# A recurrent step whose four products are each computed as two halves of 64 outputs

**Profiler page.** One profiled execution on the slowest core, in us unless ns is written; L12 is line 12 of the kernel. 1 busy time (PEld: TensorE's weight loads), 2 busy tenths in 40 slices (PEclk: granted clock), 3 DMA queues, 4 the chain that ended last, 5 costly groups with the idle time before them and its releaser, 6 DMA issues.

```text
span 569.5 us, 12902 instructions
## 1 busy us (share of the span) xinstructions
PE 559.7 (98%) x4670; PEld 500.2 (88%) x4670; DVE 305.8 (54%) x1709; ACT 256.2 (45%) x1159; POOL 88.9 (16%) x107
## 2 busy tenths in 40 slices
PE   9999999999999999999999999999999999999996
PEld 6777888788889988899999989999989999898785
DVE  2443455444655555566555665565555665652533
ACT  1333333335435455354544554445544555454551
POOL 3000000500051001500051003200141005205101
PEclk9999999999999999999999999999999999999998
DMA  8000000000000000000000000000000000000000
GB/s 339 8 2 1 2 1 2 2 1 2 1 2 1 6 1 2 1 2 5 2 2 1 2 6 2 2 2 6 2 2 1 2 6 2 1 6 1 0 2 9
DMA packets 2367, 6.26 MB, mean 11 GB/s; under 512 B 384, under 2 KB 1792, under 8 KB 2048
## 3 DMA queue, kind: packets, MB, share of 16 engines
q1 hardware_dynamic: 2304, 5.45, 2.6%
HBM read 4.92 MB, written 0.52 MB: 10 GB/s over the span
## 4 chain that ended last, share of the span: by engine, by line
PE 97%; ACT 1%; DVE 1%; issue 0%; POOL 0%; DVEq 0%
PE b L541 36%; PE bk_r L541 28%; PE bk_h L541 18%; PE bk_z L541 11%; PE b L544 4%; ACT p_t L934 0%; DVE nmax L1189 0%; ACT gf L949 0%; POOL rs L1361 0%; ACT p_e L921 0%; ACT xn_f L945 0%; DVE base L1303 0%; ACT ge L876 0%; DVE xn L1223 0%; DVE x L1213 0%
## 5 line engine op out<-in xcount | busy, mean ns | idle before, releaser
L846 ACT ACTIVATE tr<-bk_r 128x4 f32<-128x4 f32 x256 | 44.2, 173 | 148.0 <-PE bk_r L541 147.3
L987 DVE SCALAR_TENSOR_TENSOR g_in<-tr,hist 128x4 f32<-128x4 f32 x256 | 43.2, 169 | 99.1 <-ACT tr L846 96.6
L541 PE MATMUL bk_z<-hist,u_half 128*128 128x4 f32 x512 | 93.3, 253 | 0.0
L541 PE MATMUL bk_r<-kept,u_half 128*128 128x4 f32 x510 | 92.3, 252 | 0.0
L851 ACT ACTIVATE th<-bk_h 128x4 f32<-128x4 f32 x256 | 44.3, 173 | 105.8 <-PE bk_h L541 105.0
L541 PEld LDWEIGHTS bk_h<-g_in,u_half 128*128 128x128 f32 x512 | 77.7, 190 | 15.3 <-DVE g_in L987 2.2
L541 PE MATMUL bk_h<-idle 128*128 128x384 bf16 (+5 forms) x454 | 90.8, 301 | 0.0
L541 PEld LDWEIGHTS bk_r<-new,u_half 128*128 128x128 f32 x510 | 77.3, 190 | 14.6
L994 DVE SCALAR_TENSOR_TENSOR new<-tz,th 128x4 f32<-128x4 f32 x256 | 42.0, 164 | 82.9 <-ACT th L851 79.9
L541 PE MATMUL bk_h<-g_in,u_half 128*128 128x4 f32 x512 | 79.8, 226 | 0.2 <-DVE g_in L987 0.2
L541 PE MATMUL bk_r<-new,u_half 128*128 128x4 f32 x510 | 79.0, 225 | 0.0
(11 more groups left out here) (198 smaller groups left out, 884.4 us busy)
## 6 DMA issues: line engine op xcount, KB each, us to landing
ffn_sb<-ffn SPq DMA_DIRECT2D x1, 1986.0 KB, 11.6
mix_sb<-mix SPq DMA_DIRECT2D x1, 1416.0 KB, 7.3
rec_sb<-rec SPq DMA_DIRECT2D x1, 576.0 KB, 3.3
out<-fin SPq DMA_DIRECT2D x8, 64.0 KB, 1.5
x_sb<-xT SPq DMA_DIRECT2D x1, 448.0 KB, 4.4
cst_sb<-cst SPq DMA_DIRECT2D x1, 234.0 KB, 3.8
cst_sb<-cst SPq DMA_DIRECT2D x1, 64.0 KB, 3.4
x_sb<-xT SPq DMA_DIRECT2D x1, 64.0 KB, 3.1
```

The costliest lines, as they stand in the source:

```text
L541: return pe.matmul(o, w, r, start=start, stop=stop, skip_group_check=True)
L846: act.activation(tr[:, t % 2, :], at(bk_r, t), ACT.Tanh, scale=0.5).then_inc(R["r_act"], 1)
L987: dve.scalar_tensor_tensor(g_in[:, t % 2, :], tr[:, t % 2, :], 1.0, h_of(t - 1), ALU.add, ALU.mult).then_inc(R["g_ready"], 1)
```

**Old kernel.**

| | before |
|---|---|
| median of 2 runs | 571.23 us |
| the profiled execution, its time / its span | 571.35 us / 569.5 us |
| granted TensorE clock, mean | 0.997 |
| PE / weight load / DVE / ACT, busy share | 98% / 88% / 54% / 45% |
| first and last `tr` of the 256 steps, start | 9.3 us and 483.6 us |
| `tr` of two neighbouring steps with filler alone ahead of `g_in`, start | 60.17 us and 61.87 us |
| `tr` of two steps in the mixed stretch: end of the first's `g_in`, start of the next `tr` | 300.16 us and 301.56 us |
| `g_in` group of products: matmuls, loads | 512, 512 (two passes in each of 256 steps) |

**Computes.**

```python
def step(h, xs):                       # h: 4 x 128, U_*: 128 x 128
    xzt, xrt, xht = xs
    z = jax.nn.sigmoid(xzt + h @ U_z + vz)
    r = jax.nn.sigmoid(xrt + h @ U_r + vr)
    hh = jnp.tanh(xht + r * h @ U + vh)
    h_new = (1.0 - z) * h + z * hh
    return (h_new, h_new)
...
x = x + attn(gru(cond, x))             # attn here: mean over all earlier steps
x = x + ffn(moe(x, cond))              # in blocks of 32 steps, 128 rows each
```

**Patch.** Each of the four recurrent products is issued as two products of 64 outputs each: the first with weight columns 0 to 63 into partitions 0 to 63 of the bank, the second with columns 64 to 127 into partitions 64 to 127. The filler's weights shrink from 128 to 64 columns, on partitions 0 to 63 of the bank; its moving columns stay. The background products, the seeding of the banks and the tables of places keep their 128 columns and their order.

```diff
+            def halves(o, w, r):
+
+                mm(o[0:P // 2], w[:, 0:P // 2], r, start=False)
+                return mm(o[P // 2:P], w[:, P // 2:P], r, start=False)
+
             def filler(bk, n):
                 while n > 0:
-                    mm(bk[:, P:P + min(n, 3 * P)], idle[:, 0:P], idle[:, 0:min(n, 3 * P)], start=False)
+                    mm(bk[0:P // 2, P:P + min(n, 3 * P)], idle[:, 0:P // 2], idle[:, 0:min(n, 3 * P)], start=False)
                     n -= 3 * P
...
-                        mm(at(bk_r, t), u_half[:, 3, :], kept[:, t % 2, :], start=False)
+                        halves(at(bk_r, t), u_half[:, 3, :], kept[:, t % 2, :])
...
-                        mm(at(bk_r, t), u_half[:, 1, :], new[:, t % 2, :], start=False).then_inc(R["r_acc"], 1)
+                        halves(at(bk_r, t), u_half[:, 1, :], new[:, t % 2, :]).then_inc(R["r_acc"], 1)
...
-                        mm(at(bk_r, t), u_half[:, 1, :], h_of(-1), start=False).then_inc(R["r_acc"], 1)
-                    mm(at(bk_z, t), u_half[:, 0, :], h_of(t - 1), start=False).then_inc(R["z_acc"], 1)
+                        halves(at(bk_r, t), u_half[:, 1, :], h_of(-1)).then_inc(R["r_acc"], 1)
+                    halves(at(bk_z, t), u_half[:, 0, :], h_of(t - 1)).then_inc(R["z_acc"], 1)
...
-                    mm(at(bk_h, t), u_half[:, 2, :], g_in[:, t % 2, :], start=False).then_inc(R["h_acc"], 1)
+                    halves(at(bk_h, t), u_half[:, 2, :], g_in[:, t % 2, :]).then_inc(R["h_acc"], 1)
```

**Estimate beforehand.** The prediction took TensorE, filled by weight loads, to bound the kernel: 571 us plus about 10 for split products and about 25 for shape changes gave 606 us, range 545 to 650 us.

**After the run.** The edit cost 1.8% of the run time.

The changed kernel takes 581.82 us (581.71 to 581.93, two runs) against 571.23 us: a ratio of 1.0185 with a 95% interval of 1.0151 to 1.0219. It is slower by 10.6 us. The profiled execution spans 580.0 us, where the one before spans 569.5 us.

The account below looks back on a forecast made before the run.

Parts of the forecast that it names:

- TensorE sets the end, and all four products of a step count, as its queue has no slack: Recurrent loop: the chain runs through TensorE for 97% of the span, so added time counts in all 1,024 products.
- Four narrow passes take the 0.22 us of two wide ones, and 0 to 0.03 us more for each product: Recurrent products: loads cost by columns, so splitting adds only issue cost, 0 to 30 us over 1,024 products.
- strongest way to the other side: Recurrent products: halves load side by side, giving back 56 us; about 515 or 545 us; faster by over 2% 0.25.
- Where a product of 64 columns meets one of 128, the array empties and the load ahead is lost: Gaps with background: if the array must empty between shapes, part of 0.24 us overlap is lost, twice in each of 298.
- 0.05 us for each of 596 changes, 30 us: Shape changes beside background products: estimated cost of each and their total, bounded by 143 us.
- The filler shrinks in columns that nobody waits for, and gains nothing: Filler between recurrent products: its cut in columns was claimed to bring no gain.

**Why the forecast of 606 us was wrong.**

The kernel became slower, as forecast, but by 10.6 us and not by 35. The main cause of the slowdown was named: a split product of 64 columns beside a background product of 128 loses the load that ran ahead, and the gaps with background (a gap is the stretch from one `tr` or `th` to the next) grew by 20.5 us. The sum left out a gain that eats most of it: the halves run side by side, and the gaps with filler alone became 16.1 us shorter.

- *TensorE sets the end, and all four products of a step count, as its queue has no slack.* Right beside background, where the product's load waits for TensorE (0.14 us behind `g_in` or `new` on average before, 0.27 us after). Wrong where filler stands alone: in all 190 such gaps, before the change and after it, that load starts 0.05 us after `g_in` or `new` is there, and the first gap of the kernel before, which holds neither filler nor background, takes 0.85 us like the rest (0.856 us). TensorE is not waited for there, and only the one product that closes the gap counts; the chain's 95% on TensorE includes filler that delays nothing. The forecast went by the product's matmul, which follows the filler directly, and not by its load.
- *Four narrow passes take the 0.22 us of two wide ones, and 0 to 0.03 us more for each product.* This step failed. It counted the halves one after the other; they lie on different columns of the array, and run beside each other. Where filler alone stands between the products, the step fell from 1.70 to 1.51 us, and 190 such gaps gave back 16.1 us. Over all 511 gaps, the time from the closing product's first load to the next `tr` or `th` fell by 34.7 us, where the sum had about 10 us more. With both halves on the same 64 columns, and the clock still full, the step took 1.75 us, which is near what the forecast had costed. The forecast named this parallel run as its strongest way to the other side and gave it the smaller chance.
- *Where a product of 64 columns meets one of 128, the array empties and the load ahead is lost.* Right in the lost load, and this is the main cause of the slowdown: behind background the product's first load came 109 ns ahead of its matmul, and comes 2 ns ahead now, and the gaps with background grew by 0.069 us each, 20.5 us in 298, although the products in them are the faster ones. With every product but the transposes in halves, no such meeting was left in most gaps and the kernel took 524.39 us; with halves kept only where no background is near, the gaps with background returned to 0.974 us and the kernel took 564.59 us. With the products whole and only the filler narrow, a gap with filler alone took 1.09 us in place of 0.85 while the clock was full.
- *0.05 us for each of 596 changes, 30 us.* Too small, and the sum then put 25 us in for the 30 that had been worked out. The wait of the product's load behind `g_in` or `new` grew by 36.7 us in the 298 gaps with background, 0.12 us for a pair of changes, and by 42.9 us in all gaps. A pair costs 0.106 us where only the filler's width was put back beside halves, and 0.24 us beside whole products. The loss before the recurrent product is the larger one: from the start of the last background matmul to that of the product's first, 112 ns became 205 ns (medians over the steps); from the product to the background, 112 ns became 129 ns.
- *The filler shrinks in columns that nobody waits for, and gains nothing.* Wrong: with 128 columns back in the filler alone, the kernel took 598.66 us, 17 us more than with the narrow filler. The width had to fit the halves.

That the kernel became slower at all is in part luck for the forecast: its sum had a small loss in place of the products' gain, and the 42.9 us of waits came out only a little above the 34.7 us gained. The rest of the 10.6 us lies outside the gaps, 2.1 us of it behind the last `th`.

The Trainium skill, in TensorEngine Tiling (Array Packing), Key Properties, says that a change of the tiling mode drains TensorE, and that different tiles can load weights and multiply in parallel. The traces agree with both: 205 ns in place of 112 ns at the change of shape, and passes 7 ns apart on different columns against 58 ns on the same.

How the gap's loss splits between the wait for emptying and the load that can't be made ahead was not tried apart.

**What to carry to other kernels.**

Splitting a product with few moving columns over the columns of the array makes its loads run side by side, which here is worth 0.085 us for each half step that waits for such a product. It pays only while all that runs between has the same shape: count the places where shapes meet before the products that gain, because a meeting can cost more than a split gives. In the kernel with halves only where no background is near, the gaps with one meeting left took 0.904 us, and 0.855 us before any split. Either split the neighbours too (524.39 us), or split only where no other shape is near (564.59 us). And do not take an engine that filler keeps busy for the one that sets the pace: look at how long a product's load waits behind its input.

**What was not expected of the hardware.**

**The granted clock fell to half in two of the kernels with narrow filler.** With the narrow filler and whole products, the granted clock fell to half 12 us into the run, and the kernel took 1059.65 us; it rose to 1.00 at 381 us, at the start of a stretch with background and hardly any filler, and fell again at 428 us, after filler had come back at 402 us. With narrow filler and both halves on the same columns it held 1.00 while filler alone stood between products, and fell at about 66 us, just behind the first products of 128 columns in the recurrence (the seeding of the banks, from 63.65 us). With the same narrow filler and the halves on different columns it stayed at 1.00 through all 256 steps. What makes the difference is left open; that nobody waits for the columns of a filler does not make them free.

**A product can start ahead of a filler that was issued before it.** On the timeline of the kernel after:

```profile
261.05 0.28 PE L541 MATMUL bk_h<-g_in,u_half 128*64 128x4 f32 x2
261.19 0.31 PE L541 MATMUL bk_h<-idle 128*64 128x352 bf16 x1
261.34 0.17 PE L541 MATMUL bk_h<-g_in,u_half 128*64 128x4 f32 x1
...
261.37 0.20 PE L541 MATMUL bk_h<-g_in,u_half 128*64 128x4 f32 x1
```

Two of the four `g_in` matmuls start before the last filler, the first of them by 0.14 us, though that filler stands ahead of all four in the program; the other two follow it. By their columns the early two must be the second half, since the filler and the first half share columns 0 to 63; the trace marks one of them with the semaphore update, which the program puts on the second half. `th`, which waits for that update, still starts only at 261.62 us, after all four.
